# One Sign activation over a whole 2 MB adjacency transfer in a graph attention kernel

**Profiler page.** One profiled execution on the slowest core, in us unless ns is written; L12 is line 12 of the kernel. 1 busy time (PEld: TensorE's weight loads), 2 busy tenths in 40 slices (PEclk: granted clock), 3 DMA queues, 4 the chain that ended last, 5 costly groups with the idle time before them and its releaser, 6 DMA issues.

```text
span 787.6 us, 16460 instructions
## 1 busy us (share of the span) xinstructions
PE 355.8 (45%) x6364; PEld 310.3 (39%) x6364; DVE 422.0 (54%) x1730; ACT 609.8 (77%) x543; POOL 426.3 (54%) x403
## 2 busy tenths in 40 slices
PE   5941323527262543536262443727263453654342
PEld 5931213516161433526161442626152342553242
DVE  4583335282543728274553729264462757645785
ACT  2895676887888888797988879796989888779543
POOL 1010567557372856647373856737373777545670
PEclk9955555756565575757566565656556575675657
DMA  8999999999999999999999999999999999999310
GB/s 346 428 378 430 420 405 407 406 420 406 419 406 414 413 408 413 408 418 406 415 412 406 413 406 414 408 413 408 408 412 408 416 402 401 415 391 333 118 42 23
DMA packets 36016, 299.58 MB, mean 380 GB/s; under 512 B 9434, under 2 KB 11498, under 8 KB 18912
## 3 DMA queue, kind: packets, MB, share of 16 engines
q1 hardware_dynamic: 20448, 272.90, 84.4%
q0 software_dynamic: 12896, 21.54, 8.0%
q10 hardware_dynamic: 2592, 4.06, 1.4%
HBM read 298.32 MB, written 8.45 MB: 390 GB/s over the span
## 4 chain that ended last, share of the span: by engine, by line
DMA 52%; ACT 20%; DVE 12%; issue 9%; PE 6%; ACTq 0%; DVEq 0%
DMA adj_ring<-adj_t 52%; ACT mask_ring L435 15%; PE psum L1115 2%; PE psum L1084 1%; ACT L444 1%; PE psum L1069 1%; ACT agg L445 1%; DVE left L614 1%; ACT y_out L461 1%; DVE word L612 1%; DVE word L617 1%; DVE stats L803 1%; ACT expd L444 1%; ACT x_turn L473 1%; DVE res L798 1%
## 5 line engine op out<-in xcount | busy, mean ns | idle before, releaser
L435 ACT ACTIVATE mask_ring<-adj_ring,half 128x2048 bf16<-128x2048 int32 x256 | 498.6, 2000 | 121.0 <-DMA adj_ring<-adj_t 114.1
L407 POOL DMA_INDIRECT vals<-table,nbr_i x320 | 356.4, 1114 | 252.5 <-DVE nbr_i L666 126.1
L1084 PE MATMUL psum<-pack,mask_ring 128*128 128x8 bf16 x4096 | 147.5, 168 | 360.6 <-ACT mask_ring L435 360.2
L1084 PEld LDWEIGHTS psum<-pack,mask_ring 128*128 128x128 bf16 x4096 | 130.8, 103 | 398.8 <-ACT mask_ring L435 392.6
L612 DVE MAX8 word<-psum 128x8 f32<-128x512 f32 x64 | 44.4, 693 | 318.3 <-PE psum L1084 318.1
L1115 PE MATMUL psum<-vals,ident 128*128 128x129 f32 x640 | 114.6, 340 | 12.2 <-ACT agg L445 8.1
L1115 PEld LDWEIGHTS psum<-vals,ident 128*128 128x128 f32 x640 | 102.0, 245 | 12.6 <-issue 8.2
L413 POOL DMA_INDIRECT vals<-table,over_i x64 | 64.1, 1002 | 41.8 <-DVE over_i L746 20.9
L766 DVE TENSOR_TENSOR vals<-vals,wgt 128x2580 f32<-128x2580 f32 (+2 forms) x20 | 46.3, 2317 | 0.7
L617 DVE MAX8 word<-left 128x8 f32<-128x512 f32 x64 | 44.5, 695 | 2.2
L614 DVE MATCH_REPLACE8 left<-word,psum 128x512 f32<-128x512 f32 x64 | 43.6, 681 | 0.0
(11 more groups left out here) (132 smaller groups left out, 464.3 us busy)
## 6 DMA issues: line engine op xcount, KB each, us to landing
adj_ring<-adj_t SPq DMA_DIRECT2D x127, 2048.0 KB, 18.3
vals<-table,nbr_i POOLq DMA_INDIRECT x320, 7.0
table<-vals POOLq DMA_DIRECT2D x4, 1040.0 KB, 21.6
x_all<-x SPq DMA_DIRECT2D x8, 512.0 KB, 6.5
out<-y_out ACTq DMA_DIRECT2D x13, 256.0 KB, 11.3
adj_ring<-adj_t SPq DMA_DIRECT2D x2, 1024.0 KB, 10.4
vals<-table,over_i POOLq DMA_INDIRECT x64, 6.8
out<-y_out ACTq DMA_DIRECT2D x5, 128.0 KB, 1.8
```

Source lines behind the costliest of these rows:

```text
L407: nc.gpsimd.indirect_dma_start(out=found[:, k, t, s, :], out_offset=None, in_=table, in_offset=bass.IndirectOffsetOnAxis(ap=nbr_i[:, k, t, ...
L435: nc.scalar.activation(mask_ring[:, n % RM].rearrange("p q i -> p (q i)"), adj_ring[:, m % RA, n % DS * CJ:(n % DS + 1) * CJ].rearrange("p ...
L1084: op = nc.tensor.matmul(psum[:, it % 4, at:at + WJ], mask_ring[:, n % RM, q, :], pack[:, :], start=False, stop=True, skip_group_check=True)
```

**Old kernel.**

| What | Before |
|---|---|
| Median of three executions | 792.78 us |
| The profiled execution's own time | 789.61 us |
| Its span | 787.6 us |
| ScalarE (ACT) busy | 609.8 us (77%) |
| VectorE (DVE) busy | 422.0 us (54%) |
| TensorE (PE) busy | 355.8 us (45%) |
| Adjacency queue, share of 16 DMA engines over the span | 84.4% |
| Mean granted TensorE clock | 0.616 |

**Computes.**

```python
Wh = x @ W
e = leaky_relu(Wh @ a[:128] + (Wh @ a[128:]).T, 0.2)
attention = softmax(where(adj > 0, e, -9e15), axis=1)
out = layernorm(x + elu(attention @ Wh))
```

**Patch.**

`sign(n)` now handles `k` halves in one activation, two unless told otherwise. It waits for one packed half more before it starts, and raises `s_mask` by `k` when it ends. The first ten calls become a call at fill 10, one at fill 16 and one after the fills. In the main loop a call stands at the even halves alone. The last transfer keeps its two calls.

```diff
--- before.py
+++ after.py
@@ -424,17 +424,18 @@
 
         @block.scalar
         def _(act):
-            def sign(n):
+            def sign(n, k=DS):
+
                 m = n // DS
                 if n == NT * CH - 1:
                     act.wait_ge(s_adj_last, 16)
                 else:
                     act.wait_ge(s_adj[m % RA], m // RA * 16 + 16)
-                if n >= RM:
-                    act.wait_ge(s_pack, n - RM + 1)
-                nc.scalar.activation(mask_ring[:, n % RM].rearrange("p q i -> p (q i)"),
-                                     adj_ring[:, m % RA, n % DS * CJ:(n % DS + 1) * CJ].rearrange("p q i -> p (q i)"),
-                                     ACT.Sign, bias=half[:, :]).then_inc(s_mask, 1)
+                if n + k > RM:
+                    act.wait_ge(s_pack, n + k - RM)
+                nc.scalar.activation(mask_ring[:, n % RM:n % RM + k].rearrange("p r q i -> p (r q i)"),
+                                     adj_ring[:, m % RA, n % DS * CJ:(n % DS + k) * CJ].rearrange("p q i -> p (q i)"),
+                                     ACT.Sign, bias=half[:, :]).then_inc(s_mask, k)
 
             def elu(n):
 
@@ -472,10 +473,9 @@
                     act.wait_ge(s_wh, k - 3)
                 nc.scalar.activation(x_turn[:, k % 4, 0:nj * P], psum[:, k % 4, 0:nj * P], ACT.Copy,
                                      accum_out=xsums[:, k:k + 1]).then_inc(s_xc, 1)
-                if k in (10, 13, 16, 19):
+                if k in (10, 16):
                     sign((k - 10) // 3)
-            for n in range(4, 6):
-                sign(n)
+            sign(4)
             act.wait_ge(s_clip, 1)
             nc.scalar.activation(gam[:, :], clip[:, :], ACT.Exp, scale=-(1 - ALPHA)).then_inc(s_gam, 1)
             nc.scalar.activation(vals[:, :, F + 1], vals[:, :, F], ACT.Exp, bias=tmax[:, 1:2],
@@ -485,8 +485,11 @@
                                  scale=ALPHA).then_inc(s_beta, 1)
             for it in range(NT):
                 for c in range(CH):
-                    if it * CH + c >= 6:
-                        sign(it * CH + c)
+                    n = it * CH + c
+                    if n >= NT * CH - DS:
+                        sign(n, 1)
+                    elif n >= 6 and c % DS == 0:
+                        sign(n)
                     for b in range(FOURS):
                         if (it, c) == (latest[b] + 8, 1):
                             elu(b)
```

**After the run.** Run time went up by 0.55%.

| What | Before | After |
|---|---|---|
| Median | 791.02 us (six runs, 788.93 to 792.96) | 795.43 us (six runs, 793.89 to 796.14) |
| The profiled execution's own time | 789.61 us | 793.89 us |
| Its span | 787.6 us | 791.8 us |
| ScalarE busy | 609.8 us | 586.8 us |
| TensorE busy | 355.8 us | 343.3 us |

The ratio is 1.0055, with a 95% interval of 1.0031 to 1.0080: slower by 4.4 us at the medians. The kernel before was timed three more times beside the changed one, so its median here is lower than the first one of 792.78 us.

The account below looks back on a forecast made before the run. The prediction took the long middle to be bound by its transfers. Losses of 1.7 + 0.3 + 0.2 = 2.2 us over 792.78, less a little the last stages may absorb, gave 794.5 us, between 790.5 and 798.5.

Parts of the forecast that it names:

- the start: At the kernel's start: a loss of about 0.2 us, an estimate, because the third pair waits for two packed halves.
- the tail: Last tiles: the stretch after the sign at 721.33 starts about 1.7 us later; the pair at 738.01 adds 0.3 us.
- the middle: Long middle, bound by transfers: nearly all of the about 21 us saved on ScalarE falls here and counts as nothing.
- The rival: ScalarE's backlog sets when ring slots come free: a quarter of 21 us kept, about 787.5 us; faster by over 0.5%: 0.09.
- The saving of one sign: ScalarE's signs: one activation of 4096 columns takes about 3.73 us, two take 3.90; 0.17 us saved 127 times.

**Why the prediction held, and which of its steps missed.**

The time, 795.4 us, lies in the range of 790.5 to 798.5 and near the 794.5 forecast, but that is partly luck: the forecast started from 792.78 us, the early median of three; against six executions the kernel before takes 791.02 us. The direction was right; one step, the start, failed. The loss forecast was 2.2 us, and 4.4 us was measured (ratio 1.0055, interval 1.0031 to 1.0080), so the change counts as slower by over 0.5%, which had a chance of 0.17, while "within 0.5%" had 0.74; the interval holds both. The measured loss has a luck of its own. Executions of the kernel before gather near 789.6 and near 792.9 us. Three of the six here were in the lower group, but only eight of 35 in a later session, whose median was 792.59 us; 795.43 us would be 2.8 us over that.

**The main cause.** The change makes ScalarE's signs coarser (a sign turns adjacency words into the mask that TensorE packs, a whole 2 MB transfer at once in place of two halves), so the other engines get their work later, and this costs time at the two ends of the kernel, where no transfer hides it. With one sign a transfer at both ends alone, eight transfers, the kernel took 794.62 us, ratio 1.0036 (1.0019 to 1.0052); with halves at both ends and one sign in the 119 transfers between, 791.66 us, ratio 0.9985 (0.9968 to 1.0002). How the loss divides between the start and the tail is not fixed by the times: with the tail coarse and the start in halves the kernel took 791.75 us, ratio 1.0000 (0.9983 to 1.0016), which is 1.2 us (0.0015) over the kernel with halves at both ends, with overlapping intervals.

**That the middle is bound by transfers and gives nothing back** was right. The signs' busy time fell by 23.7 us (498.6 to 474.9; 21 were forecast), the idle time ahead of them rose by 22.6 us, and the DMA engines stayed at a share of 1.01 and 411 GB/s between 300 and 500 us. A gain of up to 2.5 us in the middle lies inside the interval of 0.9968 to 1.0002 above and isn't excluded. The rival, that ScalarE's backlog sets when ring slots come free and a quarter of the 21 us (5.25 us) is kept, falls with these 2.5 us.

**The saving of one sign** was forecast as 0.17 us, a fixed part of 0.27 us less some overlap, from the times of a 128-column and a 2048-column activation. It was 0.19 us: two signs took 3.90 us and one takes 3.71. Back to back, with nothing between them, eight half signs in a row lasted 15.24 us and four whole ones 14.49 us: again 0.19 us for each instruction gone. The Trainium skill, in "Perfetto Trace Analysis", section "Optimizing Scalar/DVE Operations", gives about 93 ns of engine time for each ScalarE instruction on SBUF, and says that the profiled latency is about twice this because half of it overlaps with the next instruction. By that figure alone an instruction less would save about 0.09 us back to back, an estimate; the 0.19 us measured here is twice as much, and the measurement decides. The same section says that where an engine isn't saturated but makes others wait, breaking up instructions may let work finish sooner. This case's traces agree: with halves in tile 61 TensorE began its first pack 1.71 us sooner after the sign's start.

**The tail** was right in both steps as steps of the chain that ended last; its cost in the total is less sure. The forecast took the sign of tile 61's second transfer, where TensorE packs the first half (16 matmuls over the mask), compacts, runs a product and only then packs the second half: 1.7 us later was forecast, and the time from the sign to the first pack went from 1.94 to 3.65 us, 1.71 more. With that one transfer split again it was 1.94 us again, and the kernel took 793.00 us, ratio 1.0008 (0.9990 to 1.0026). For tile 62's second transfer 0.3 us was forecast and the chain shows 0.24 (16 more matmuls behind the sign, less the sign's saving), but by the last sign the two chains are no further apart than ahead of this step (3.70 and 3.69 us). The total doesn't show the 2.0 us by themselves: the kernel with a coarse tail and a start in halves had an interval that ends 1.3 us above the kernel before.

**The start** was the step that failed: its 0.2 us, an estimate without a working, stood for one wait alone, "because the third pair waits for two packed halves" (TensorE has to have packed them before the third transfer's sign may start). That wait exists: with one sign for the third transfer alone its sign came 0.41 us later after the first one (14.91 us in place of 14.50), and the kernel was not slower (ratio 1.0001, 0.9986 to 1.0016). But the changed kernel needs 17.15 us there, 2.65 more. Overlooked was the interplay of the fills with the signs between them. A fill is one step in which TensorE transposes up to three tiles of `x` into PSUM and ScalarE copies them out. TensorE needs 1.00 us for a fill, ScalarE 0.46, and TensorE may be three fills ahead at most. A half sign after every three fills gave TensorE the time to fill that lead again, every 3.28 us; one long sign after every six gives it once, and three of the six fills then wait 0.4 us each, at 1.00 us apiece. Six fills with their sign take 8.00 us in place of 6.56. The ring slot of the third transfer then comes free late: its sign ends at 43.63 us in place of 42.10. Between 100 and 680 us the issues of the stream are on average 1.1 us behind those of the kernel before; at a DMA share of 1.01 the lag stays. The other kernels with this start were 0.7, 1.0 and 2.5 us behind, and the three with halves in the fills 0.1, 0.4 and 1.1 us ahead, so the direction holds in all seven profiles and the size varies. With the first six signs put back in halves the kernel took 791.75 us, ratio 1.0000 (0.9983 to 1.0016); with the first three transfers changed alone, ratio 1.0015 (0.9994 to 1.0036). The second gives the start 1.2 us, with an interval from below zero to 2.8; the first, set against the changed kernel's 1.0055 of an earlier session, gives 4.4 us. Within one session the kernel with both ends coarse and halves between (ratio 1.0036, from 1.0019) lies clear above the one with only its start in halves (1.0000, up to 1.0016), 2.9 us, but they differ in the middle too. The runs don't fix the start's cost closer.

**What else differs between the two profiles.** The chain of the changed kernel is 4.3 us longer, and less of that is the change than the sum of the steps suggests. It is 0.77 us behind where a product of ten matmuls starts near 698 us, the part that the start can account for. That product took 1.22 us at a granted clock of 1.0 (2.4 GHz) before and 2.36 us at 0.5 (1.2 GHz) after, 1.14 us more. TensorE had been working without a pause since 693.88 us before, where the clock rose in the half microsecond from 697.0, and since 694.64 us after, where it rose between 702 and 703. At tile 61's sign the distance is 1.98 us, 1.71 us come there, and another product near 770 us took 1.89 us in place of 1.30, 0.59 more. So about 1.7 of the 4.3 us are two products at a lower clock. The kernel with only the third transfer changed had the product near 698 us at the low level too (2.36 us at 697.32), with a stream that was ahead, so this difference varies between kernels and runs and isn't shown to be a consequence of the change.

**What to carry to other kernels.**

Merging two instructions of an engine that waits for transfers saves time that nobody needs, and makes its consumer's first piece later; keep the fine pieces wherever transfers aren't what everyone waits for, which here means the start and the last tiles, not the last transfer alone. Where a long instruction stands between short ones that two engines make in turn, what counts is how often the slower engine gets time to rebuild its lead, so spread the long work evenly. Here the stream, at a DMA share of 1.01, still had the lag of its first refills, about 1 us, 600 us later.

**What the runs showed of the hardware that was not expected.**

The executions of one kernel fell into two clusters on the same chip: of the 35 of the kernel before, beside the first four experiments, eight took 788.8 to 790.8 us (median 789.6) and 27 took 791.8 to 794.2 us (median 792.9). That distance of 3.3 us is of the size of the whole effect studied. The two kernels with one sign a transfer throughout both ends had no execution under 793.3 us in 18, while each of the other five changed kernels had at least one under 790.6; why is open. The first sign, with the same work ahead of it in all eight profiles, started between 22.19 and 23.71 us. Where the last products fall relative to the granted clock's changes is one difference seen in the profiles: the ten matmuls near 698 us took 1.22 us at a granted clock of 1.0 in the three profiled executions of 788.75 to 791.39 us, and 2.36 us at 0.5 in the five of 792.99 to 795.41 us. That it makes the clusters wasn't tried.
